# Attention result kept in SBUF, gather places growing from nine to thirteen, and table pieces issued ahead of TensorE's units

### What is the reference?

```python
xn = layernorm(x)                                   # x: 8 sequences x 2048 tokens x 1024
# attention: a recurrence over the tokens of a sequence
xk, xv, xr = mixes of xn with the token before (time_mix_k, _v, _r)
k, v, sr = xk @ Wk.T, xv @ Wv.T, sigmoid(xr @ Wr.T)
s = (sr * wkv(-exp(time_decay), time_first, k, v)) @ Wo.T
# feed forward: for each token 4 heads x 8 of 16384 experts, and a dense MLP of 4096 hidden
q = xn @ Wq.T; top 8 of 128 keys on either side, top 8 of the 64 sums -> indices, scores
w = silu(einsum(xn, down_embed[indices])) * softmax(scores)
experts = einsum(w, up_embed[indices])
mlp = (silu(xn @ Wg.T) * (xn @ Wu.T)) @ Wd.T
out = x + s * silu(mlp + experts)
```

### What was edited?

The attention result is kept in SBUF (`rw_all`) and no longer stored to DRAM and read back. The 20 hidden blocks of stage one come in five groups of 8, 4, 3, 2 and 3 instead of four of 5; six of their units run between the transposes of the input, and the units of a step are chosen by a cost in matmuls instead of 4.5 a step. Of the identity matmuls that add the earlier groups, those of the right half are replaced by an addition on VectorE. Gate and up weights have five buffers, from hidden block 12 on four, instead of six. The number of table pieces issued before such a load follows the cost of the units done, times 9/8, instead of 7/4 a unit. The places for gathered rows are 9 for the first 80 gathers, 11 up to gather 144, and 13 after. Four pairs of late weights wait for the MLP units, two for the attention as well. Products of odd gathers are written over the gathered rows; `x` has three buffers in stage two instead of four.

```diff
+RINGS = ((0, 9), (80, 11), (144, 13))
+NSLOT = RINGS[-1][1]
-GP = 5
-NGRP = 4
+GROUPS = (8, 4, 3, 2, 3)
+NGRP = len(GROUPS)
-NGU = 6
+NGU = 5
...
-    d_rw = nc.dram_tensor("rw_scr", [NT, 128, KC * 128], BF16, kind="Internal").ap()
...
-    order = []
+    order = [("mlp", ic, b) for ic, b in ((0, 0), (1, 0), (0, 1), (1, 1), (0, 2), (0, 3))]
+    NPRE = len(order)
     for grp in range(NGRP):
-        order += [("mlp", GP * grp + c, b) for c in range(GP) for b in range(NB)]
-        order += [("down", grp, t) for t in range(NT)]
+        ic0, ic1 = FIRST[grp], FIRST[grp + 1]
+        if grp == 0:
+            order += mlps(1, 2, 3)
+        for ic in range(ic0 + (1 if grp else 2), ic1 - 1):
+            order += mlps(ic, 0, 1, 2, 3)
+        order += mlps(ic1 - 1, 0, 1) + downs(grp, 0, 4) + mlps(ic1 - 1, 2, 3) + downs(grp, 4, 9)
+        if grp + 1 < NGRP:
+            order += mlps(ic1, 0, 1) + downs(grp, 9, 14) + mlps(ic1, 2) + downs(grp, 14, 16) + mlps(ic1, 3)
+        else:
+            order += downs(grp, 9, 16)
...
+    cost = [0]
+    for what, i, j in order:
+        cost.append(cost[-1] + (16 if what == "mlp" else 2 * GROUPS[i] + (i > 0)))
+
+    step_at = [NPRE]
+    for u0, u1, n1 in ((0, 16, at["down", 1, NT - 1] + 1), (16, 24, at["down", 3, NT - 1] + 1), (24, 32, NUN)):
+        n0 = step_at[-1]
+        for u in range(u0, u1):
+            goal = cost[n0] + (cost[n1] - cost[n0]) * (u + 1 - u0) / (u1 - u0)
+            step_at.append(min(range(n0, n1 + 1), key=lambda n: abs(cost[n] - goal)))
     def units(u):
-        return range(9 * u // 2, 9 * (u + 1) // 2)
+        return range(step_at[u], step_at[u + 1])
+
+    def pieces_by(end):
+        if end <= NPRE:
+            return NTAB + 2
+        return min(NCH, NTAB + 2 + 9 * NCH * (cost[end] - cost[NPRE]) // (8 * (cost[NUN] - cost[NPRE])))
+
+    def gu_buf(c):
+        return c % NGU if c < 2 * FIRST[2] else (c - 4) % 4
+
+    gu_last = [max([p for p in range(c) if gu_buf(p) == gu_buf(c)], default=None) for c in range(2 * NICA)]
...
@@ GpSimd: the loads of gate and up weights and the table pieces
-        for ic in range(NGU // 2, NICA):
+        for c in range(NGU, 2 * NICA):
+            p = gu_last[c]
...
-            end = at["mlp", ic - NGU // 2, NB - 1] + 1
-            while n < NTAB + 2 + 7 * end // 4:
+            end = at["mlp", p // 2, NB - 1] + 1
+            while n < pieces_by(end):
                 cast_tab(n)
                 n += 1
-            e.wait_ge(pe_u, end)
-            load_gu(2 * ic)
-            load_gu(2 * ic + 1)
+            e.wait_ge(pe_u if p % 2 else pe_g, end)
+            load_gu(c)
         while n < NCH:
             cast_tab(n)
             n += 1
...
-        for i in range(NGUX):
+        for i in range(4):
+            load_gul(i)
+        e.wait_ge(pe_k, NU)
+        e.wait_ge(pe_v, NU)
+        e.wait_ge(pe_r, NU)
+        for i in range(4, 2 * NSEG):
             load_gul(i)
...
-                if n >= NSLOT:
-                    e.wait_ge(pe_up, n - NSLOT + 1)
+                if slot_last[n] is not None:
+                    e.wait_ge(pe_up, slot_last[n] + 1)
+                elif slot_of[n] >= RINGS[0][1]:
+                    e.wait_ge(pe_wo, 2 if slot_of[n] < RINGS[1][1] else 4)
                 e.indirect_dma_start(
-                    out=gslot[n % NSLOT], out_offset=None, in_=d_tabb,
-                    in_offset=IndirectOffsetOnAxis(ap=expi[:, n:n + 1], axis=0)).then_inc(gath[n % NSLOT], 16)
+                    out=gslot[slot_of[n]], out_offset=None, in_=d_tabb,
+                    in_offset=IndirectOffsetOnAxis(ap=expi[:, n:n + 1], axis=0)).then_inc(gath[slot_of[n]], 16)
...
@@ TensorE: down units, and units between the transposes
-                if i:
-                    e.matmul(ps[n % 2], c_identb[:], ya[j][:, ts(s, 512)], start=True, stop=False)
+                if i and s == 0:
+                    e.matmul(ps[n % 2], c_identb[:], ya[j][:, 0:512], start=True, stop=False)
...
+            if t >= 5 and t % 2:
+                b = order[(t - 5) // 2][2]
+                e.wait_ge(ac_xfm, 4 * b + 4)
+                mlp_unit((t - 5) // 2)
...
-                mm = e.matmul(ps_o[:, ts(n, 512)], rwt[w % 2][:, ts(c)], wo_c[c][:, ts(n, 512)],
+                mm = e.matmul(ps_o[:, ts(n, 512)], rw_t[w][:, ts(c)], wo_c[c][:, ts(n, 512)],
...
@@ VectorE
-                e.tensor_copy(out=ya[j][:, 512:1024], in_=ps_u[n % 2]).then_inc(dv_h1, 1)
+                if i:
+                    e.tensor_tensor(out=ya[j][:, 512:1024], in0=ya[j][:, 512:1024], in1=ps_u[n % 2],
+                                    op=ALU.add).then_inc(dv_h1, 1)
+                else:
+                    e.tensor_copy(out=ya[j][:, 512:1024], in_=ps_u[n % 2]).then_inc(dv_h1, 1)
...
-                    e.tensor_tensor(out=pdot[q % 2], in0=gslot[slot][:, 0:1024], in1=xnl,
+                    e.tensor_tensor(out=gslot[slot][:, 0:1024], in0=gslot[slot][:, 0:1024], in1=xnl,
                                     op=ALU.mult).then_inc(dv_prod, 1)
...
@@ ScalarE
-        def store_rw(u):
-            b, m = u // KC, u % KC
-            if m % 2:
-                e.wait_ge(dv_rwkv, u + 1)
-                e.dma_start(out=d_rw[ts(b, 4), :, ts(m // 2, 256)].rearrange("t p n -> p t n"),
-                            in_=sr[u // 2 % 2].rearrange("p t a n -> p t (a n)")).then_inc(st_rw[u // 2 % 2], 16)
```

More of the change, by code:

```diff
@@ L28 @@
 NTAB = 6
-NSLOT = 13
+RINGS = ((0, 9), (80, 11), (144, 13))
+NSLOT = RINGS[-1][1]
 NG = 32
-GP = 5
-NGRP = 4
-NICA = GP * NGRP
+GROUPS = (8, 4, 3, 2, 3)
+NGRP = len(GROUPS)
+FIRST = [sum(GROUPS[:g]) for g in range(NGRP + 1)]
+NICA = FIRST[-1]
 NICB = NIC - NICA
 NSEG = NICB // 4
-NGU = 6
+NGU = 5
 A_YA = 0
-A_HA = A_YA + NT * 2048
-A_WDA = A_HA + NB * 4 * GP * 256
-A_WK = A_WDA + GP * 2048
+A_RW = A_YA + NT * 2048
+A_WK = A_RW + NT * 2048
 A_WV = A_WK + 16384
@@ L47 @@
 A_XN = A_WQ + 8192
-A_GU = A_XN + KC * XS * 2
-A_ZB = A_GU + NGU * 2048
+A_ZB = A_XN + KC * XS * 2
 A_Z2 = A_ZB + 2 * 2 * 516 * 4
-A_SR = A_Z2 + 2 * 2048
-A_Q = A_SR + 2 * 2048
+A_Q = A_Z2 + 2 * 2048
 A_TK = A_Q + 4096
 A_KEYS = A_TK + 4096
[L55 to L63, removed]
+A_GU = A_KEYS + 2048
+A_X = A_GU + 4 * 2048
+A_END = A_X + 5 * 2048
+H_AT = [None, [A_RW + 24576, A_RW + 28672, A_RW + 16384, A_RW + 20480]]
+H_AT += [[A_RW + 24576, A_RW + 28672, A_X]] * 2 + [[A_X, A_WQ, A_WQ + 4096]]
+W_AT = [[A_X + (1 + c) * 2048 for c in range(4)] + [A_RW + 16384 + c * 2048 for c in range(4)],
+        [A_X + (1 + c) * 2048 for c in range(4)]] + [[A_X + (2 + c) * 2048 for c in range(3)]] * 3
+B_SLOT = [A_MIX + i * 4096 for i in range(6)] + [A_WK + i * 4096 for i in range(3)]
+B_SLOT += [A_YA, A_RW, A_YA + 4096, A_RW + 4096]
+B_GU = [A_XN + i * 8192 for i in range(4)] + [A_WK + 12288 + i * 8192 for i in range(2 * NSEG - 4)]
+B_XT = [A_WK + 28672 + i * 4096 for i in range(3)]
+B_OT = A_WK + 40960
 B_XNL = B_OT + 4096
-B_RWT = B_XNL + 2048
-B_XF = B_RWT + 2 * 2048
-B_HM = B_XF + 2048
+B_XF = B_XNL + 2048
+B_HM = A_WQ
 B_HT = B_HM + NSEG * 1024
 B_DG = B_HT + NSEG * 1024
[L70 to L75, removed]
+B_WO = [A_ZB + c * 2048 for c in range(6)] + [A_Q + c * 2048 for c in range(2)]
+B_WD = [A_GU + c * 2048 for c in range(9)] + [A_Q + (2 + c) * 2048 for c in range(3)]
+assert B_XF + 2048 <= A_MIX and B_DG + 1024 <= A_XN and NICB <= 12
 def ts(i, n=128):
@@ L144, in u32 @@
         return ar_u[:, off // 4:off // 4 + n]
-    xin = [f32(A_YA + i * 4096, 1024) for i in range(4)] + [f32(A_MIX + 8192 + i * 4096, 1024) for i in range(4)]
+    xin = [f32(A_RW + 16384 + i * 4096, 1024) for i in range(4)] + [f32(A_MIX + 8192 + i * 4096, 1024) for i in range(4)]
     x_at = (0, 1, 2, 3, 4, 5, 6, 7, 0, 1, 2, 3, 6, 7, 0, 1)
@@ L178, in build @@
     gslot = [b16(o, 2048) for o in B_SLOT]
-    wd_ic = [b16(B_WD + i * 2048, 1024) for i in range(NICB)]
-    wo_c = [b16(B_WO + i * 2048, 1024) for i in range(KC)]
+    wd_ic = [b16(o, 1024) for o in B_WD]
+    wo_c = [b16(o, 1024) for o in B_WO]
     xnl = b16(B_XNL, 1024)
-    rwt = [b16(B_RWT + i * 2048, 1024) for i in range(2)]
     xf = b16(B_XF, 1024)
@@ L222, in build @@
     ld_gu = [sem("ld_gu%d" % i) for i in range(NGU)]
-    ld_wda = [sem("ld_wda%d" % i) for i in range(GP)]
-    st_rw = [sem("st_rw%d" % i) for i in range(2)]
+    ld_wda = [sem("ld_wda%d" % i) for i in range(8)]
     gath = [sem("gath%d" % i) for i in range(NSLOT)]
@@ L228, in build @@
     ld_wo = sem("ld_wo")
-    ld_rw = [sem("ld_rw%d" % i) for i in range(2)]
-    ld_xt = [sem("ld_xt%d" % i) for i in range(4)]
-    st_out = [sem("st_out%d" % i) for i in range(4)]
+    ld_xt = [sem("ld_xt%d" % i) for i in range(3)]
+    st_out = [sem("st_out%d" % i) for i in range(3)]
     pool_iota = sem("pool_iota")
@@ L255, in n_prod, with mlps, downs @@
         return n // 2
-    order = []
-    for grp in range(NGRP):
-        order += [("mlp", GP * grp + c, b) for c in range(GP) for b in range(NB)]
-        order += [("down", grp, t) for t in range(NT)]
```

(174 more changed lines are left out.)

135 lines of the change are left out of this document (56 added, 79 removed).

### What does the profiler show before the change?

How to read it: one execution, slowest core, us unless ns; L and a number is a source line. 1 busy time by engine, 2 the same in 40 slices (tenths; PEclk the granted TensorE clock), 3 DMA queues, 4 the chain that set the end, 5 groups by cost and what they waited for, 6 DMA issues and landing times.

```text
span 1792.0 us, 24697 instructions; the slowest of 8 cores (1772.3 to 1792.0 us)
## 1 busy us (share of the span) xinstructions
PE 1346.3 (75%) x5952; PEld 562.6 (31%) x5952; DVE 1255.1 (70%) x2891; ACT 853.4 (48%) x1717; POOL 825.1 (46%) x908
## 2 busy tenths in 40 slices
PE   1699879987999699980546777777777677776767
PEld 1344334432444244330212222222223232322322
DVE  6756785678667866770437777777777777877767
ACT  3634553455444644430325555455555554555545
POOL 3212122222222222224556667667776666676764
PEclk9999989998999999995768989988898898999889
DMA  9999999999999999999999999999999999999996
GB/s 231 178 118 123 124 108 124 124 121 112 124 123 123 114 132 119 115 111 184 260 261 320 325 329 317 325 323 319 321 325 319 319 330 324 316 323 324 319 319 227
DMA packets 147851, 405.62 MB, mean 226 GB/s; under 512 B 15872, under 2 KB 24064, under 8 KB 147712
## 3 DMA queue, kind: packets, MB, share of 16 engines
q0 software_dynamic: 129760, 370.47, 93.6%
q1 hardware_dynamic: 9360, 29.36, 4.9%
q10 hardware_dynamic: 8592, 4.22, 1.2%
HBM read 493.38 MB, written 79.69 MB: 320 GB/s over the span
## 4 chain that ended last, share of the span: by engine, by line
DMA 57%; issue 16%; PE 10%; DVE 6%; POOL 5%; ACT 4%; another core or an unknown queue 1%; DVEq 0%; ACTq 0%; POOLq 0%
DMA tabb<-upE 22%; DMA arena<-tabb,expi 18%; DMA tabb<-downE 17%; ACT arena L1167 3%; PE ps_b L574 3%; DVE arena L976 3%; POOL arena L421 2%; PE ps_a L640 2%; PE ps_b L585 2%; PE ps_d L640 2%; DVE arena L983 1%; DVE arena L927 1%; ACT wfin L1172 1%; POOL arena L388 1%
## 5 line engine op out<-in xcount | busy, mean ns | idle before, releaser
L421 POOL DMA_INDIRECT arena<-tabb,expi x512 | 617.9, 1207 | 304.4 <-issue 143.8
L976 DVE SCALAR_TENSOR_TENSOR arena<-arena 128x1024 bf16<-128x1024 bf16 x256 | 313.0, 1223 | 135.4 <-DMA arena<-tabb,expi 108.2
L1167 ACT ACTIVATE arena<-arena 128x1024 bf16<-128x1024 bf16 x256 | 270.4, 1056 | 234.8 <-DVE arena L983 182.4
L640 PE MATMUL ps_a<-arena 128*128 128x512 bf16 x512 | 169.6, 419 | 194.4 <-DVE arena L927 173.4
L640 PE MATMUL ps_d<-arena 128*128 128x512 bf16 x512 | 169.1, 420 | 116.5 <-DVE arena L927 89.5
L927 DVE TENSOR_SCALAR arena<-c_identb,wfin,probs 128x128 bf16<-128x128 bf16 x512 | 168.6, 329 | 76.1 <-ACT wfin L1172 55.7
L983 DVE TENSOR_TENSOR arena<-arena 128x1024 bf16<-128x1024 bf16 x256 | 175.9, 687 | 47.1 <-DMA arena<-tabb,expi 41.5
L343 POOL DMA_DIRECT2D tabb<-upE x128 | 66.3, 518 | 304.3 <-DMA tabb<-upE 292.6
L343 POOL DMA_DIRECT2D tabb<-downE x128 | 66.3, 518 | 265.4 <-DMA tabb<-downE 252.5
L1172 ACT ACTIVATE wfin<-dots 128x1 f32<-128x1 f32 x512 | 100.8, 202 | 160.9 <-DVE arena L976 91.1
L445 PE MATMUL ps_b<-arena 128*128 128x512 bf16 x640 | 151.8, 379 | 10.6 <-DVE arena L870 9.9
(11 more groups left out here) (130 smaller groups left out, 2054.0 us busy)
## 6 DMA issues: line engine op xcount, KB each, us to landing
tabb<-downE POOLq DMA_DIRECT2D x128, 256.0 KB, 16.3
tabb<-upE POOLq DMA_DIRECT2D x128, 256.0 KB, 16.3
arena<-x_nat SPq DMA_DIRECT2D x32, 512.0 KB, 12.4
arena<-wgS POOLq DMA_DIRECT2D x32, 256.0 KB, 16.3
arena<-wuS POOLq DMA_DIRECT2D x32, 256.0 KB, 17.4
arena<-wdT POOLq DMA_DIRECT2D x32, 256.0 KB, 18.5
arena<-tabb,expi POOLq DMA_INDIRECT x512
out_nat<-arena SPq DMA_DIRECT2D x15, 512.0 KB
```

What stands on the lines that cost most here:

```text
L421: e.indirect_dma_start(out=gslot[n % NSLOT], out_offset=None, in_=d_tabb, in_offset=IndirectOffsetOnAxis(ap=expi[:, n:n + 1], axis=0)).the ...
L640: mm = e.matmul(ps_e[w % 2][:, ts(n, 512)], diag[g % 4], gslot[slot][:, 1024 + n * 512:1536 + n * 512], start=(g == 0), stop=(g == NG - 1))
L976: e.scalar_tensor_tensor(out=gslot[slot][:, 0:1024], in0=gslot[slot][:, 0:1024], scalar=1.0, in1=xnl, op0=ALU.mult, op1=ALU.mult, accum_ou ...
L1167: e.activation(out=pdot[q % 2], in_=pdot[q % 2], func=AF.Copy, accum_out=dots[:, g:g + 1]).then_inc(ac_dots, 1)
```

### How fast was the old version?

| what | value |
|---|---|
| time, median of 3 runs | 1784.88 us (1781.25 to 1799.79) |
| the profiled execution's own time | 1793.8 us |
| its span on the slowest core | 1792.0 us |
| spans of the 8 cores | 1772.3 to 1792.0 us |
| granted clock, by core | 0.904 to 0.923 |
| busy TensorE / VectorE / ScalarE / GpSimd | 75% / 70% / 48% / 46% |
| moved by DMA | 405.62 MB |
| chain that ended last: table copies / gathers | 39% / 18% of the span |

### Faster or slower?

Slower: a run takes 3.7% more time than it did.

The changed kernel took 1856.59 us (median of 4 runs, 1850.77 to 1901.2) where the kernel before took 1785.82 us (4 runs, 1781.25 to 1799.79). The ratio is 1.0372, with a 95% interval of 1.0296 to 1.0447: slower by 3.7%. The profiled execution took 1855.34 us; its cores' spans are 1822.4 to 1853.8 us (before 1772.3 to 1792.0). The middle core (mean of the fourth and fifth span) went from 1782.4 to 1825.5 us, so 43 us later; the slowest core lost 62.

What follows compares the result with a forecast made beforehand. Transfers were taken to bound the kernel from end to end. From 1785 us, 33 saved, 35 lost to idle DMA engines and 5 to fewer gather places gave 1792, stated as 1790 us, range 1750 to 1822.

Steps and rivals of the forecast that it cites:

- The saving: Attention result's DRAM traffic: dropping the store saves 21 us of DMA time, dropping the reload some 12; 33 us together.
- The idle time: End of stage one: late weights load only after block 19's units end at 843, so DMA engines idle about 35 us.
- 15 had been counted from matmuls: TensorE's last steps: 60 matmuls each instead of some 93 in 23 us, so about 15 us a step.
- not 784: Issue of the last table piece: 804.6 us before, less the 21 us of the store, gives 784.
- not the bound: TensorE: six early units and 32 fewer identity matmuls shorten its work, but the transfers bound the kernel throughout.
- gathers were to begin only when TensorE has stopped: Between stage one and the gathers: TensorE has stopped by about 807 us before the change, and gathers begin only after.
- The third case: Last steps of TensorE: they take 23 us as before, giving about 1815 us; no separate chance stated.
- The strongest way to the other side: TensorE has weights earlier than counted, DMA engines never run dry, the 33 us stay won: 1752 us; no separate chance.
- The nine places: First 80 gathers: nine places for gathered rows instead of twelve or thirteen may cost 5 us.

### Why was the prediction wrong?

It said 1790 us, at most 1822, and the kernel took 1856.6. Its terms were 33 us saved, since the attention result no longer goes through DRAM, 35 us lost to idle DMA engines at the end of stage one, and 5 us lost to fewer places for gathered rows.

**The main cause.** In the changed kernel the weights of the last hidden block may be issued only when all 256 table pieces are out, and at that moment TensorE still has about a quarter of its steps ahead of it, with no transfer left to go beside them. Nothing moved for 81 us between 790 and 900 us, and the first gather came 75 us later than before. With one number changed, the pace at which table pieces run ahead of TensorE's units from 9/8 to 1 (and VectorE's search for the best keys, which the change had split up, in one piece in both kernels), the ratio to the kernel before fell from 1.030 to 1.006, and the first gather went out at 859 us instead of 902. With the search whole and the pace left at 9/8 the first gather stayed at 902 us, and with the pace 1 in the first half alone, then a rise to the same 256 pieces, it came at 906. So it is the number of pieces ahead of the last weights that counts. It is not the pace alone, though: the kernel before, given pieces an eighth ahead, ran at 0.996 of its time. It has 20 pieces left when its last weights go out, and its last block is through before those are.

**The saving: right.** The forecast was 33 us, 21 for the store and 12 for the reload of the attention result. By the queues' shares of the span their DMA time fell by 21.5 and 13.7 us. As an estimate of what that won, 81 us of empty engines (core 3) and 43 us of loss (the middle core) leave 81 - 43 = 38 us. The last piece went out at 772 us instead of 799 (middle of the cores), but that is no measure of the store alone: five loads of weights that went ahead of it before (three of the down units, two of block 19) now go behind it. In the same way four late loads that followed the first gather now go ahead of it, within the 28 us by which the time behind it fell.

**The idle time: right in kind, far too small. This is the step that failed.** The prediction said that the weights of block 19 land near 800 us, that its four units end some three steps on, at 843, and that the DMA engines idle for about 35 us. It placed TensorE in front of block 19 as the weights came. It was not there: the weights' issue at 780 us was itself released by TensorE's end of block 17, since only two blocks have buffers by then. Block 18 was still to be done. TensorE's timeline from 770 to 910 us, core 3, has the end of block 17, the first unit of block 18, and the first and the last unit of block 19 (one line of each):

```profile
777.91 1.90 PE L489 MATMUL ps_c<-arena 128*128 128x512 bf16 x8
...
786.58 1.90 PE L489 MATMUL ps_b<-arena 128*128 128x512 bf16 x8
...
812.44 1.90 PE L489 MATMUL ps_b<-arena 128*128 128x512 bf16 x8
...
864.65 1.89 PE L489 MATMUL ps_c<-arena 128*128 128x512 bf16 x8
```

Block 19's first unit began at 812 us and its last ended at 866. The steps were longer too: seven receptance units from 774 to 897 us make 17.5 us a step, where 15 had been counted from matmuls; VectorE was busy for 43 of 50 us from 800 to 850, and TensorE for 41. And the table was out at 772, not 784. So the stretch from the last piece to the end of block 19 was 94 us, where 59 had been forecast; the late weights did not fill the time up to the attention's end either, and 81 us of idle time stand where 35 were put. With 81 for 35 and nothing for the places the forecast's own sum gives 1785 - 33 + 81 = 1833 us, already beyond its range; about 20 us of the rest up to 1857 are the two late cores below. The stretch hardly depends on the pace: from block 19's up weights to the late weights it was 86 to 87 us at the pace 9/8 and at the pace 1 (81 to 82 with the search whole).

Two premises went with this step. TensorE's work was put down as "not the bound"; between 790 and 865 us no transfer was under way and TensorE's units, with VectorE and ScalarE behind them, set the end. And gathers were to begin only when TensorE has stopped; in the kernel before with the pieces an eighth ahead the first gather went out at 829 us, and TensorE's last down unit ended at 844. In the program the first gather waits for the attention's last units, and not for the last down unit.

**The third case, 1815 us** (last steps of 23 us), had the right direction for a wrong reason: there were more steps, not steps that long.

**The strongest way to the other side, 1752 us,** asked that TensorE have its weights early enough for the engines never to run dry. With the pace at 7/8 instead of 9/8 it did have them (2.5 us of waits), and the kernel still took 1.017 of the time before: the program then had to wait for TensorE in the middle of the stage, at a DMA share of 0.86. Even with its weights in time TensorE ended stage one at 840 us, not at 807 as before, although 32 matmuls fewer were to be done and six units ran early. Its waits for VectorE's split search, 31 us, are new; for the results of the down units it waited some 40 us in both. But with the search whole at pace 1 the gathers came no earlier, so what sets that end is open.

**The nine places: no cost to be seen.** 5 us had been put down; the time behind the first gather became shorter on seven of eight cores and 4 us longer on one, and the DMA share of core 3 was 0.99 to 1.00 from 900 to 1050 us. Since the reload left that stretch too, a cost of some us is not excluded.

**What stays open.** In the profiled execution two cores of one die took 943 and 949 us from the first gather to their end, the other six 920 to 929, at the same DMA share but with fewer GB/s (282 against 299 from 950 to 1050 us on core 3 and core 6). This is why the slowest core lost about 20 us more than the middle one. No run explains it.

The Trainium skill, "DMA: Bandwidth & Descriptors", section "Anatomy of one DMA", says that a wait for a semaphore happens in the program that issues the transfer, ahead of the issue, and not in the DMA engines. The trace agrees: GpSimd waited 524 us for earlier pieces, and the weights behind them in its program went out only after. The Trainium skill, "Perfetto Trace Analysis", section "Optimization Strategy", says that where the most contended engine changes over time, interleaving the regimes may help. The trace agrees here too: the change drew apart two kinds of work that the kernel before had kept side by side, and 81 us without a transfer came of it.

### What carries over to other kernels?

Where one engine's program issues both a background copy and the loads that the compute waits for, the number of copies ahead of the last load decides how much of the copy is left to run beside the compute's tail. Keep about as much of it back as that tail lasts (an estimate for here: 87 us from the last weights, some 30 pieces of about 3 us each; no run kept back just that many). With 53 kept back, at the pace 7/8, the engines idled in the middle of the stage instead. So see from the share of DMA by windows whether the idle time went or only moved. When a forecast counts steps from the landing of a load, look first at what releases the issue of that load: it says where the compute stands.

### What did the runs show of the hardware?

After its longest wait TensorE ran the first matmuls at about half speed. The timeline of TensorE in the changed kernel, core 3, around its longest wait for weights, and the windows about it:

```profile
403.65 1.90 PE L489 MATMUL ps_b<-arena 128*128 128x512 bf16 x8
426.28 3.56 PE L489 MATMUL ps_c<-arena 128*128 128x512 bf16 x8 [20.73 <-DMA arena<-wuS]
429.65 1.92 PE L489 MATMUL ps_a<-arena 128*128 128x512 bf16 x8
```
```profile
410.00:420.00 10.00, 0.00 (x0) 0.00 (x0) 0.00 (x0) 0.00 (x0) 0.87 (x2) 0.50 1.01 136
426.00:430.00 4.00, 3.72 (x10) 1.39 (x11) 0.00 (x0) 0.00 (x0) 0.00 (x0) 0.54 1.02 118
430.00:440.00 10.00, 10.00 (x48) 4.49 (x46) 5.88 (x11) 3.73 (x4) 3.14 (x6) 1.00 1.00 119
```

The eight matmuls after 20.73 us of idling took 3.56 us, and those before and after 1.90: nearly twice as long, as at 1.2 instead of 2.4 GHz. The granted clock says the same: 0.50 while TensorE stood still, 0.54 in the 4 us after, 1.00 from 430 us on. The price is small beside the wait, 1.7 us on 20.7. So a low mean of the granted clock over a stretch with waits (0.81 from 400 to 500 us) tells mostly of the waits themselves, since the time in which TensorE stands still counts in it.
